# A mixture-of-experts layer on eight cores: order of stores and gathers, a limit on weight loads under way, and a reordered final pass

### Which function is being tuned?

```python
x = layernorm(x + linear_attention(x, Wq, Wk, Wv, Wo))       # x1, [2048, 1024]
Sm = softmax(x @ Wg.T).T                                     # [8 experts, 2048]
G, I = top_k(Sm, 512)
ex = x[I]                                                    # [8, 512, 1024]
h1 = gelu(ex @ W1 + b1)                                      # [8, 512, 4096]
out = G[..., None] * (h1 @ W2 + b2)
new_x = zeros_like(x).at[I].add(out)
x = layernorm(x + new_x)
```

### Which lines change?

The last group's bf16 store is issued ahead of its f32 store. GpSimd refills slots 8 to 13 two by two as the f32 store of groups 1, 2 and 3 lands, where it waited for all four. From piece 14 on a piece is issued only when the piece four before it has landed. The scatter-adds of an expert stand two pieces earlier in GpSimd's order, and the gathers of the next expert one piece earlier (from expert 1 on). The final pass no longer waits for xsel ahead of its x1acc loads; VectorE takes the statistics of chunks 0 to 7, then goes through chunks 0 to 11, then evicts the first half of the last expert, then takes chunks 12 to 15 with the first two evictions of the second half between them.

```diff
--- before.py
+++ after.py
@@ -34,6 +34,7 @@
 S_ORDER = [[0, 1, 2, 3], [2, 3, 0, 1]]
 AM_OFF = [0, 512, 896, 1152]
 EARLY = 6
+AHEAD = 4
 
 
 def piece_done(gi):
@@ -371,18 +372,25 @@
             load_xT(3)
             load_xn(2)
             load_xn(3)
-            for g in range(NG):
+            def store_x1(g):
                 sync.wait_ge(s_norm, 4 * (g + 1))
                 sync.dma_start(
                     out=x1acc[512 * g:512 * (g + 1), :].rearrange("(c p) d -> p c d", p=128),
                     in_=xn[g]).then_inc(s_x1st[g], 16)
+
+            def store_x1b(g):
                 sync.wait_ge(s_nb, 4 * (g + 1))
                 sync.dma_start(
                     out=x1bf[512 * g:512 * (g + 1), :].rearrange("(c p) d -> p c d", p=128),
                     in_=x1b[g]).then_inc(s_x1b, 16)
 
+            for g in range(NG - 1):
+                store_x1(g)
+                store_x1b(g)
+            store_x1b(NG - 1)
+            store_x1(NG - 1)
+
             sync.wait_ge(s_gsc, 16 * NS * (E - 1))
-            sync.wait_ge(s_xsel, 16 * NS)
             for c in range(NCH):
                 if c % 2 == 0:
                     sync.wait_ge(s_tffn, piece_done((E - 1) * NPC + 2 + c // 2))
@@ -399,6 +407,7 @@
             def wload(gi):
                 e, k = divmod(gi, NPC)
                 if gi >= RING:
+                    gpsimd.wait_ge(s_wld[(gi - AHEAD) % RING], 16 * ((gi - AHEAD) // RING + 1))
                     gpsimd.wait_ge(s_tffn, piece_done(gi - RING))
                 src = w1_d[e, k] if k < 8 else w2_d[e, (k - 8) // 4, (k - 8) % 4]
                 gpsimd.dma_start(out=ring[:, gi % RING, :],
@@ -473,16 +482,16 @@
             gathers(0)
             wload(6)
             wload(7)
-            for g in range(NG):
+            for g in range(1, NG):
                 gpsimd.wait_ge(s_x1st[g], 16)
-            for gi in range(8, RING):
-                wload(gi)
+                wload(6 + 2 * g)
+                wload(7 + 2 * g)
             for gi in range(RING, E * NPC):
                 e, k = divmod(gi - RING, NPC)
-                if k == 0 and e > 0:
-                    scatter_adds(e - 1)
+                if k == 14 and e < E - 1:
+                    scatter_adds(e)
                 wload(gi)
-                if k == (3 if e > 0 else 6) and e + 1 < E:
+                if k == (2 if e > 0 else 6) and e + 1 < E:
                     gathers(e + 1)
                 if k == 8 and e + 1 < E:
                     b2load(e + 1)
@@ -1156,20 +1165,25 @@
                 vector.scalar_tensor_tensor(xs, b2bc[:], G2[(E - 1) % 2][:, sN:sN + 1], xs,
                                             ALU.mult, ALU.add).then_inc(s_b2v, 1)
             vector.wait_ge(s_b2v, NS * E)
-            for i in range(NS):
-                last_half(0, i)
+
             def fin_var(i):
                 sN = S_ORDER[1][i]
                 last_half(1, i)
                 vector.bn_aggr(fin_mv[:, sN, :], fin_st[:, sN, :]).then_inc(s_fvar, 1)
 
-            stats2(0)
-            for c in range(NCH):
-                if c + 1 < NCH:
-                    stats2(c + 1)
+            for c in range(8):
+                stats2(c)
+            for c in range(12):
+                if c + 8 < 12:
+                    stats2(c + 8)
                 shift_of(c)
-                if c in (10, 13):
-                    fin_var((c - 10) // 3)
+            for i in range(NS):
+                last_half(0, i)
+            for c in range(12, NCH):
+                stats2(c)
+                shift_of(c)
+                if c % 2 == 1:
+                    fin_var((c - 13) // 2)
 
             def fin_shift_of(i):
                 sN = S_ORDER[1][i]
```

### What did one profiled run look like?

The page is one execution under the profiler, slowest core; times in us unless marked ns, Lnnn a source line. Parts: engine busy times, 40 slices in busy tenths (PEclk is TensorE's granted clock), DMA queues, the critical chain, the costliest instruction groups (busy, mean ns, idle before and its releaser), DMA issues.

```text
span 1109.9 us, 13134 instructions; the slowest of 8 cores (1090.7 to 1109.9 us)
## 1 busy us (share of the span) xinstructions
PE 981.3 (88%) x4908; PEld 452.9 (41%) x4999; DVE 252.0 (23%) x679; ACT 278.1 (25%) x419; POOL 210.0 (19%) x244
## 2 busy tenths in 40 slices
PE   4873149999999999999999999999979999999991
PEld 2431024444444444444444444444434444444440
DVE  3677735211110021002011201120112001100283
ACT  1343023301330133012311231123101330133074
POOL 0266020200320031103020302030202203020101
PEclk9775559999999999999999999999989999999996
DMA  9989979999999999999999999999999999998595
GB/s 270 330 186 225 290 175 174 172 185 178 170 169 188 174 172 165 184 173 174 164 184 174 171 163 181 177 173 163 178 180 169 161 168 177 172 163 152 178 364 224
DMA packets 39390, 210.55 MB, mean 190 GB/s; under 512 B 4448, under 2 KB 4960, under 8 KB 22304
## 3 DMA queue, kind: packets, MB, share of 16 engines
q0 software_dynamic: 26432, 161.51, 84.7%
q1 hardware_dynamic: 12464, 47.92, 12.8%
q10 hardware_dynamic: 432, 0.27, 0.1%
HBM read 306.17 MB, written 37.75 MB: 310 GB/s over the span
## 4 chain that ended last, share of the span: by engine, by line
PE 66%; DMA 12%; another core or an unknown queue 6%; DVE 6%; issue 4%; SPq 2%; POOL 1%; ACT 1%; DVEq 0%; ACTq 0%; POOLq 0%
PE bank L759 34%; PE bank L782 28%; DMA exg<-x1bf,idx 8%; DMA x1bf<-exT 2%; DMA cf_s<-cf 2%; SPq L376 1%; PE bank L698 1%; DMA exT<-x1acc,idx 1%; DVE half_st L1129 1%; PE bank L510 1%; DVE half_st L1130 1%; POOL exg L412 1%; DVE ring L882 1%; DVE outsb L1144 1%
## 5 line engine op out<-in xcount | busy, mean ns | idle before, releaser
L759 PE MATMUL bank<-exT,ring 128*128 128x512 bf16 x2006 | 445.7, 380 | 4.5 <-ACT exT L1282 1.8
L782 PE MATMUL bank<-ring,big 128*128 128x512 bf16 x1876 | 420.3, 381 | 2.3
L759 PEld LDWEIGHTS bank<-exT,ring 128*128 128x128 bf16 x2048 | 198.4, 98 | 241.8 <-issue 8.0
L782 PEld LDWEIGHTS bank<-ring,big 128*128 128x128 bf16 x1920 | 187.7, 98 | 222.8 <-issue 4.6
L1293 ACT ACTIVATE big<-bank,b1f 128x512 bf16<-128x512 f32 x256 | 175.9, 687 | 314.6 <-PE bank L759 313.5
L404 POOL DMA_DIRECT2D ring<-w x128 | 73.9, 592 | 529.3 <-PE bank L782 347.4
L1282 ACT ACTIVATE exT<-bank 128x1024 bf16<-128x1024 bf16 x32 | 32.6, 1023 | 392.9 <-PE bank L698 392.9
L1123 DVE SCALAR_TENSOR_TENSOR outsb<-bank,G,outsb 128x512 f32<-128x512 f32 x56 | 42.1, 751 | 386.8 <-PE bank L782 386.8
L412 POOL DMA_INDIRECT exg<-x1bf,idx x32 | 34.1, 1066 | 186.2 <-DVE idx L978 144.9
L994 DVE CAST b2bc<-bank 128x512 bf16<-128x512 f32 x16 | 11.1, 692 | 224.4 <-PE bank L706 224.2
L427 POOL DMA_INDIRECT x1acc<-outsb,idx x28 | 52.0, 1857 | 10.5 <-issue 9.6
(11 more groups left out here) (201 smaller groups left out, 382.7 us busy)
## 6 DMA issues: line engine op xcount, KB each, us to landing
ring<-w POOLq DMA_DIRECT2D x128, 1024.0 KB, 42.2
ring<-x1acc SPq DMA_DIRECT2D x16, 512.0 KB, 11.5
out<-ring SPq DMA_DIRECT2D x16, 512.0 KB, 8.1
big<-xT SPq DMA_DIRECT2D x3, 2048.0 KB, 16.2
ring<-x SPq DMA_DIRECT2D x3, 2048.0 KB, 22.6
x1acc<-ring SPq DMA_DIRECT2D x3, 2048.0 KB, 37.9
big<-xT SPq DMA_DIRECT2D x2, 1024.0 KB, 12.6
outsb<-x SPq DMA_DIRECT2D x1, 2048.0 KB, 25.4
```

Of the source, the lines that this page charges most:

```text
L759: mm = tensor.matmul(bank[kk % 2][:], slot[gi % RING][:, kt, 128 * jj:128 * (jj + 1)], exT2[e % 2][:, kt * KSEL:(kt + 1) * KSEL], start=(k ...
L782: mm = tensor.matmul(PS4[sN][:], h1T(8 * q + f)[:, 128 * sN:128 * (sN + 1)], slot[gi % RING][:, f, :], start=(q == 0 and f == 0), stop=(q ...
```

### How long did it take before?

| what | value |
|---|---|
| time, median of 3 runs | 1117.56 us (1114.46 to 1177.98) |
| profiled execution: its time, span of its slowest core | 1111.8 us, 1109.9 us |
| spans of the eight cores | 1090.7 to 1109.9 us |
| TensorE matmul busy | 981.3 us (88%) |
| VectorE, ScalarE, GpSimd busy | 252.0, 278.1, 210.0 us |
| granted TensorE clock, mean of the slowest core | 0.936 |
| first FFN matmul of expert 0 | at 157.86 us |
| row indices of expert 0 written by VectorE (idx, L978) | at 133.67 us, 0.17 us long |
| first gather of expert 0 issued (L412) | at 145.77 us |
| TensorE's waits for gathers between 200 and 1000 us (slowest core) | 8.6 us in 3 waits, longest 5.7 us |
| the gathers of the last expert's own rows end | at 1045.95 us |
| TensorE idle ahead of the last half (L718), for VectorE's outsb | 3.00 us |
| first and last scatter of the output (L500) issued | at 1095.83 and 1101.08 us |

### What happened to the run time?

Slower: a run takes 2.3% more time than it did.

The changed kernel takes 1136.58 us (median of 4 runs, 1134.84 to 1138.1), the kernel before 1116.01 us in the same comparison (median of 4 runs, 1108.37 to 1177.98). The ratio is 1.0232, with a 95% interval of 1.0204 to 1.026: slower. Runs in which the cores of one die had a lower clock (the 1177.98 us is one) are left out of every ratio here, so a ratio is not the quotient of the medians, and for one experiment only two runs remain and it is told by their times alone. The profiled execution took 1136.11 us and its slowest core, the one read here as before, spans 1134.4 us; the eight cores span 1115.4 to 1134.4 us, against 1090.7 to 1109.9 us before.

What follows compares the result with a forecast made beforehand. TensorE was taken to bound the experts, transfers three stretches around and between them. Start 9, middle 8 and end 14 sum to 31 us, of which about 29 was kept: 1088 us, range 1074 to 1108.

Steps and rivals of the forecast that it cites:

- The end: After TensorE's last half: one eviction, a norm and a scatter stay, about 5 us; 11 us plus a 3 us wait go.
- Most chunks should now be finished during the last expert: Final pass: most normalization chunks done before TensorE's last half ends, leaving about 5 us behind it; 11 us gained.
- the 3 us wait: TensorE's 3.00 us wait ahead of its last half, 1055.61 to 1085.08, was to go.
- the risk: Last expert: chunks that load late may delay VectorE's first-half evictions; with less gain on other cores, 31 became about 29 us.
- The middle: Between experts: scatters and gathers stand earlier, at most four pieces ahead, so the 121.57 us interval shortens; 8 us on this core.
- The start: Before expert 0: last bf16 store starts near 112, not after the f32 store; indices bound the gain to 11, 9 taken.
- The rival that was named: Weight loads: if 42.2 us is transfer pace, experts take 169 us, total about 1500; slower by over 2%: 0.07.

### Why was the prediction wrong?

The change was forecast to make the kernel faster, 1088 us with a range of 1074 to 1108; it made it slower, 1136.58 us against 1116.01. Up to the last expert the kernel won 13.4 us on the slowest core, where 17 were forecast; from the end of the last expert's first half on it lost 37.9, where 14 were to be won.

The main cause is the new final pass. VectorE puts twelve chunks ahead of the evictions of the last expert's first output half, and TensorE's second half waits for those evictions: 51.04 us in the changed kernel, 3.00 us before. VectorE's time goes to these chunks only after it has waited for the last expert's own rows, which come late because the chunk loads no longer wait for them. With VectorE's old order alone put back the ratio to the kernel before fell from 1.0232 to 1.0059; with the wait of the x1acc loads for the last expert's rows put back alone, to 1.0127; with both, to 0.9954. The new final pass alone, in the kernel before, gave 1.0271. So of the loss (about 26 us by the ratio) some 19 us + 12 us are VectorE's order and the missing wait, and the other parts of the change give back about 5 us. The profile agrees: the twelve chunks took 30.1 us ahead of the evictions and shortened the tail by 10.9, which leaves 19.2.

Step by step:

- **The end, forecast at 14 us of gain: 11 from chunks done early, 3 from a wait that goes.** The step that failed is "Most chunks should now be finished during the last expert", and with it "plus the 3 us wait go". Not one chunk was begun on VectorE when the first half ended at 1039.22: the first statistics run at 1055.69. The loads could not even start before the scatters of the expert before had landed, at 1007.37, 52 us into the last expert. The 3 us wait did not go but grew by 48 us. What is left behind TensorE's last matmul did fall, from 24.8 to 13.9 us, 10.9 us for the 11 forecast; but that number came out by luck: twelve of the chunks were taken not beside TensorE's work, as forecast, but while it stood for 51.04 us. The prediction named the risk, that late chunks may delay the evictions, and took 2 us off its sum for it and for the other cores together.
- **What hid behind that step.** VectorE went through its instructions in program order: it stood 59.09 us in the wait for the rows and began the chunks only behind it, at 1055.69, while with the chunks moved ahead of that wait they began at 1036.61. So two things stand ahead of the evictions. The first is the wait for the last expert's rows. As the loads of x1acc no longer waited for these gathers, both ran at the same time, and the gathers took 38.36 us from the last issue in place of 11.76; with the loads held back again they took 22.58, and with the loads beside them but GpSimd's old order 20.52. So loads and late weight pieces each delayed them. The rows were ready at 1050.65, 4.5 us later than before, although the last expert had begun 13.4 us earlier. The second is the twelve chunks, 30.11 us from 1055.69 to 1085.80. Both lie on the path, since TensorE has only the second half left to do. The Trainium skill says on "DMA: Bandwidth & Descriptors", section "Queues, rings and completion order", that each DMA engine takes turns between the queues it has work for, packet by packet; the gathers' 38.36 us beside SyncE's loads agree with that, while no run here shows the turns themselves.
- **Neither half of the order could be mended alone.** With the evictions put first but the chunks' new order kept, TensorE's wait fell to 21.6 us, but the kernel then ended 36.5 us behind TensorE's last matmul: the chunks ran late, and the second-half evictions stood behind them. With the chunks put ahead of the wait for the rows, the ratio was 1.0167: the chunks' own data came in until 1065.11, and the shifts, behind eight statistics, ran from 1069.69 to 1086.41 at ScalarE's pace. In the changed kernel the loads started 38.6 us earlier (1007.50 in place of 1046.07), but were not finished earlier by as much: a 512 KB chunk took 30.4 us to land in place of 11.5.
- **The middle, forecast at 8 us.** On the profiled core it came: the long interval between two experts went from 121.57 to 113.54 us, and with what the start and other experts gave the last one began at 955.33 and not at 968.72. It does not hold everywhere. With the whole final pass put back, four cores still waited 9.0 to 11.9 us for gathers between experts and the others 3.2 to 6.2. But with the old order between the experts (the new final pass alone) the eight cores of the same chip waited 4.7 to 15.0 us, more than the 0.8 to 8.6 of the profile before. In these profiles, one of each kernel, the new order shortens the mean of the eight cores from 4.4 us to 1.7 and from 9.2 to 7.3, about 2 to 3 us and not the 8 us sized on one core.
- **The start, forecast at 9 us.** It gave 2.5: the first FFN matmul moved from 157.86 to 155.39. The store started 11 us earlier, as forecast, but took 28.00 us to land in place of 20.63, and the gathers went out 3.5 us earlier, at 142.26.
- **The rival that was named,** that four pieces under way would starve TensorE, did not happen. A piece's time to landing fell from 42.2 to 26.5 us, and between 250 and 950 us the DMA moved 173 GB/s in both kernels. With the same bytes moved in the same time, what went away of the 42.2 us was time in the queue and not the pace of a transfer. The loss came from a place that the prediction had counted as a gain.

Left open is why TensorE waits longer for the gathers between experts in the later runs, with the old order as with the new, than in the two profiles that were compared first (1.7 us on the slowest core of the changed kernel), and why the bf16 store took 28.00 us.

### What carries over to other kernels?

When work is moved ahead of something on an in-order engine, look at what it stands in front of: here VectorE's evictions release TensorE's only remaining work, and filler in front of them is paid in full once TensorE waits for them. Ask when the filler's data can be there under the traffic of that stretch, not how long the filler takes. Taking away a wait that kept two transfers apart is a change of its own: here the small one that the path needs paid for the large one beside it.

### What did the runs show that was not expected?

The two prices of the final pass add up, closer than intervals of 0.2 to 0.4% let one count on: 0.0173 for the order with and without the wait, 0.0105 for the wait in either order. And a gain of 30 us in TensorE's wait was worth next to nothing when only the evictions were moved: it took 1145.17 and 1145.77 us in two runs, some 2% over the kernel before, as the changed kernel was.

The gathers of the last expert's 512 rows make a square of their own. From the last issue to the landing they took, on the slowest core (in brackets, on the eight cores, to VectorE's start on the rows):

| us | last weight piece 51 to 53 us ahead (38 to 53) | last weight piece 14 us ahead (14 to 16) |
|---|---|---|
| chunk loads wait for the rows | 11.76 (10.5 to 16.3) | 22.58 (22.2 to 28.9) |
| 8 MB of chunk loads beside them | 20.52 (20.3 to 29.0) | 38.36 (36.7 to 40.8) |

The four are the kernel before, the changed kernel with the wait put back, the new final pass alone, and the changed kernel. On the slowest core each kind of traffic costs these gathers 9 to 11 us by itself, and the two together 26.6.
